# Layer boundaries of a four-layer graph attention kernel: maximum over TensorE, y in other pieces, a quarter of the casts on ScalarE

**Trace summary.** One profiled execution on the slowest core, in us unless ns is written; L12 is line 12 of the kernel. 1 busy time (PEld: TensorE's weight loads), 2 busy tenths in 40 slices (PEclk: granted clock), 3 DMA queues, 4 the chain that ended last, 5 costly groups with the idle time before them and its releaser, 6 DMA issues.

```text
span 3475.5 us, 59315 instructions
## 1 busy us (share of the span) xinstructions
PE 3277.6 (94%) x17981; PEld 2480.4 (71%) x17981; DVE 3228.0 (93%) x6665; ACT 1397.4 (40%) x2191; POOL 1546.2 (44%) x1284
## 2 busy tenths in 40 slices
PE   3999999999999799999799999999989999999998
PEld 3999999999999778888665555555545555555555
DVE  8898898988989799999899999999989999999998
ACT  2554454544545330000154444444435444444443
POOL 3000000000000030101297878778768777777776
PEclk8999999999999899999899999999999999999999
DMA  6887787877878433444222222222221222222220
GB/s 238 315 328 274 285 318 288 316 288 282 316 288 317 185 127 143 152 155 154 94 88 76 91 79 88 79 76 91 79 79 62 96 84 75 91 79 87 91 78 31
DMA packets 91641, 561.36 MB, mean 162 GB/s; under 512 B 10384, under 2 KB 19728, under 8 KB 25872
## 3 DMA queue, kind: packets, MB, share of 16 engines
q1 hardware_dynamic: 77888, 541.10, 41.6%
q10 hardware_dynamic: 13520, 17.44, 1.4%
HBM read 474.62 MB, written 71.30 MB: 157 GB/s over the span
## 4 chain that ended last, share of the span: by engine, by line
PE 52%; issue 17%; POOL 15%; DVE 13%; ACT 2%; DVEq 1%; POOLq 0%; ACTq 0%; DMA 0%
PE ps L721 17%; PE ps L759 13%; POOL split_lo L346 13%; PE ps L765 10%; DVE pair L940 4%; PE ps L775 3%; PE ps L773 3%; PE ps L772 3%; DVE split L940 3%; PE ps L639 2%; DVE bytes_in L813 1%; POOL xsums L331 1%; PE ps L741 1%; ACT split_hi L590 1%; POOL rstd L322 1%
## 5 line engine op out<-in xcount | busy, mean ns | idle before, releaser
L346 POOL TENSOR_TENSOR split_lo<-split,split_hi 128x512 fp32r<-128x512 f32 x1024 | 1289.6, 1287 | 335.1 <-ACT split_hi L590 332.7
L765 PE MATMUL ps<-full,y_full 128*128 128x512 f32 x2048 | 1047.6, 593 | 3.5 <-DVE full L940 3.5
L721 PE MATMUL ps<-y,pair 128*128 128x129 f32 x8192 | 996.3, 280 | 24.9 <-issue 16.1
L721 PEld LDWEIGHTS ps<-y,pair 128*128 128x128 f32 x8192 | 958.6, 195 | 36.1 <-issue 23.8
L590 ACT ACTIVATE split_hi<-split 128x512 fp32r<-128x512 f32 x1024 | 624.7, 628 | 827.0 <-DVE split L940 791.1
L772 PE MATMUL ps<-split_hi,y_split_r 128*128 128x512 f32 x1024 | 811.9, 793 | 0.0
L940 DVE SCALAR_TENSOR_TENSOR full<-ps,ccol,mask 128x512 f32<-128x512 f32 x1024 | 762.6, 745 | 22.2 <-PE ps L765 0.8
L940 DVE SCALAR_TENSOR_TENSOR split<-ps,ccol,mask 128x512 f32<-128x512 f32 x1024 | 760.6, 743 | 0.0
L940 DVE SCALAR_TENSOR_TENSOR pair<-w_rows,ccol,mask 128x512 f32<-128x512 f32 x1024 | 719.9, 760 | 3.5
L322 POOL TENSOR_TENSOR rstd<-spread,power 128x4 f32<-128x4 f32 x64 | 75.7, 1183 | 1370.3 <-DVE minus L1002 1370.3
L759 PE MATMUL ps<-bits_r,y_r 128*128 128x512 f32 x2048 | 472.0, 391 | 9.8 <-issue 5.9
(11 more groups left out here) (105 smaller groups left out, 1793.2 us busy)
## 6 DMA issues: line engine op xcount, KB each, us to landing
adj_in<-in_adj_dram SPq DMA_DIRECT2D x256, 1024.0 KB, 6.9
mask<-mask_scratch SPq DMA_DIRECT2D x192, 1024.0 KB, 4.8
mask_scratch<-mask SPq DMA_DIRECT2D x64, 1024.0 KB, 4.2
X<-Xnew ACTq DMA_DIRECT2D x48, 256.0 KB, 4.2
X<-in_x_dram SPq DMA_DIRECT2D x4, 1024.0 KB, 14.0
out_dram<-Xnew ACTq DMA_DIRECT2D x16, 256.0 KB, 2.2
arows<-in_L_gnn_a_dram ACTq DMA_DIRECT2D x1, 128.0 KB, 5.6
W<-in_L_gnn_W_fc_dram ACTq DMA_DIRECT2D x1, 64.0 KB, 7.4
```

The source lines that it names most:

```text
L346: nc.gpsimd.tensor_tensor(split_lo[:, c % RING, :], split[:, c % RING, :], split_hi[:, c % RING, :].bitcast(F32), ALU.subtract).then_inc(l ...
L721: mm = pe.matmul(sums0(slot)[:, t, 0:VC], pair[:, c % RING, b, t * P:(t + 1) * P], y[:, PB * m + 2 * c + b, :], start=False, stop=end and ...
L765: pe.matmul(to, y_full[:, c, :], full[:, c % RING, :], start=opens, stop=False, skip_group_check=True).then_inc(full_free, 1)
```

**Starting point.**

| what | value |
|---|---|
| time, median of 3 runs | 3475.91 us (3475.02 to 3477.38) |
| time of the profiled execution | 3477.3 us |
| span of the profiled execution | 3475.5 us, mean granted clock 0.977 |
| busy TensorE, VectorE, GpSimd, ScalarE | 94%, 93%, 44%, 40% of the span |
| casts of the mask in layer 1, VectorE | 1024, 386.1 us |
| matmuls of layer 1 on the mask, TensorE | 2048, 472.0 us |

**Task.**

```python
def layer(x, adj, W, b, a_src, a_dst, slope):
    H = x @ W + b                                    # layer 0: H = x
    e = leaky_relu((H @ a_src)[:, None] + (H @ a_dst)[None, :], slope)
    e = jnp.where(adj > 0, e, -9e15)
    return softmax(e, axis=1) @ H                    # layer 3: elu of this
...
x = layernorm(x + layer_l(x, adj, ...), axis=-1)     # l = 0, 1, 2, 3
```

**Patch.** The maximum over the partitions is no longer taken by GpSimd's `partition_all_reduce`. VectorE multiplies the identity by the column of partial maxima, TensorE multiplies that by ones, and VectorE reduces the result along the row. `y_full` is made in four parts, of which the later ones are made within the first superblock. The y of layer 1 is made in nine pieces (of 2, 2, 4, ..., 4 chunks) instead of sixteen, the raw products by VectorE in one instruction each instead of by ScalarE row by row, and most pieces within the first superblock. In layer 1 ScalarE casts every fourth chunk of the mask. The mean of layers 1 to 3 goes to another PSUM bank. The diff is cut to its core: declarations, the counts on semaphores of the mask loads and the loop over the superblocks of layer 1 on ScalarE are left out.

```diff
...
 RING = 8
 LAYERS = 4
 AHEAD = 1
+EVERY = 4
+CASTS = CHUNKS // EVERY
+PIECES = [2, 2] + [4] * 7
+STARTS = [sum(PIECES[:q]) for q in range(len(PIECES))]
 SLOPE = [0.01, None, 0.2, 0.2]
 EPS = 1e-5
 KAPPA = 8.0
...
 
         NAT = ps[:, 2:4, :].rearrange("p k (t e) -> p (k t) e", t=2)
         X_SUM = ps[:, 3, 0:1]
-        MEAN_BANK = 0
+        T_BANK = 5
+
+        def mean_bank(l):
+            return 4 if l else 0
+
         HAS_S = (0, 2, 3)
         s_before = {l: sum(S for k in HAS_S if k < l) for l in range(LAYERS)}
 
...
             return ((l - 2) * S + s) * NC + c
 
         def y_count(l, q):
-            return (l - 1) * S + q
+
+            return q if l == 1 else len(PIECES) + (l - 2) * S + q
+
+        def dve_casts(s, m):
+
+            return S * NC + (s * PARTS + m) * (CHUNKS - CASTS)
+
+        def act_casts(s, m):
+
+            return (s * PARTS + m) * CASTS
 
         block = ctx.enter_context(nc.Block())
 
...
 
                 pool.wait_ge(y_high_made, y_count(l, q + 1))
                 if l == 1:
-                    b = slice(TILES * q, TILES * (q + 1))
-                    nc.gpsimd.tensor_tensor(y1_r[:, b, 1, :], y1_raw[:, q % 2, :, :],
+                    n = 2 * PIECES[q]
+                    b = slice(2 * STARTS[q], 2 * STARTS[q] + n)
+                    nc.gpsimd.tensor_tensor(y1_r[:, b, 1, :], y1_raw[:, q % 3, 0:n, :],
                                             y1_r[:, b, 0, :].bitcast(F32), ALU.subtract).then_inc(y_made, 1)
                 else:
                     b = slice(2 * q, 2 * q + 2)
...
             for q in range(S // 2):
                 add_input(q)
             for l in range(LAYERS):
-                pool.wait_ge(tpart_made, l + 1)
-                nc.gpsimd.partition_all_reduce(tmax[:, :], tpart[:, :], P, RMAX).then_inc(tmax_made, 1)
                 if l:
-                    for q in range(S if l == 1 else AHEAD):
+                    for q in range(len(PIECES) if l == 1 else AHEAD):
                         low_values(l, q)
                 if l == 0:
                     for q in range(S // 2, S):
...
                 nc.scalar.activation(halves[:, m, t, :], ps[:, 4 + t, :].bitcast(U16), ACT.Copy)\
                     .then_inc(piece_kept, 1)
 
-            def high_values(l, q):
-
-                raw = y1_raw if l == 1 else y_split_raw
+            def high_values(q):
+
+                n = 2 * PIECES[q]
+                act.wait_ge(y_raw_made, q + 1)
+                nc.scalar.activation(y1_r[:, 2 * STARTS[q]:2 * STARTS[q] + n, 0, :], y1_raw[:, q % 3, 0:n, :],
+                                     ACT.Copy).then_inc(y_high_made, 1)
+
+            def high_split_values(l, q):
+
                 if q >= 2:
                     act.wait_ge(y_made, y_count(l, q - 1))
-                for t in range(0 if l == 1 else 1, TILES, 1 if l == 1 else 2):
+                for t in range(1, TILES, 2):
                     k = TILES * q + t
-                    to = raw[:, q % 2, t if l == 1 else t // 2, :]
-                    nc.scalar.activation(to[:, 0:DL], X[:, k, 0:DL], ACT.Identity, scale=vcol[:, k:k + 1])
-                v = vcol[:, TILES * q:TILES * (q + 1)]
-                if l > 1:
-                    v = v.rearrange("p (c b) -> p c b", b=2)[:, :, 1]
-                nc.scalar.activation(raw[:, q % 2, :, DL], v, ACT.Copy).then_inc(y_raw_made, 1)
+                    nc.scalar.activation(y_split_raw[:, q % 2, t // 2, 0:DL], X[:, k, 0:DL], ACT.Identity,
+                                         scale=vcol[:, k:k + 1])
+                v = vcol[:, TILES * q:TILES * (q + 1)].rearrange("p (c b) -> p c b", b=2)[:, :, 1]
+                nc.scalar.activation(y_split_raw[:, q % 2, :, DL], v, ACT.Copy).then_inc(y_raw_made, 1)
                 act.wait_ge(y_raw_made, y_count(l, q + 1))
-                to = y1_r[:, TILES * q:TILES * (q + 1), 0, :] if l == 1 else y_split_r[:, 2 * q:2 * q + 2, 0, :]
-                nc.scalar.activation(to, raw[:, q % 2, :, :], ACT.Copy).then_inc(y_high_made, 1)
+                nc.scalar.activation(y_split_r[:, 2 * q:2 * q + 2, 0, :], y_split_raw[:, q % 2, :, :], ACT.Copy)\
+                    .then_inc(y_high_made, 1)
+
+            def cast_chunk(s, k):
+
+                c = EVERY * k + EVERY - 1
+                if k % CASTS == 0:
+                    act.wait_ge(mask_loaded[k // CASTS], 16 * (s + 1))
+                act.wait_ge(pair_free, (S + s) * NC + c + 1)
+                bits = pairs[:, c // CHUNKS, :, c % CHUNKS, :, :].rearrange("p t i b -> p b t i")
+                nc.scalar.activation(bits_r[:, c % RING, :, :].rearrange("p b (t i) -> p b t i", t=TILES), bits,
+                                     ACT.Copy).then_inc(cast_made, 1)
 
             def make_diag(l, s):
 
...
                     sign_piece(0, 0)
                     for t in range(TILES):
                         keep_piece(0, 0, t)
+                if l == 1:
+                    high_values(0)
+                    high_values(1)
                 act.wait_ge(mean_summed, l + 1)
-                nc.scalar.activation(mean[:, :], ps[:, MEAN_BANK, 0:D], ACT.Copy).then_inc(mean_kept, 1)
+                nc.scalar.activation(mean[:, :], ps[:, mean_bank(l), 0:D], ACT.Copy).then_inc(mean_kept, 1)
                 if l == 0:
                     sign_piece(0, 1)
                     return
-                for q in range(S if l == 1 else AHEAD):
-                    high_values(l, q)
+                for q in range(AHEAD if l > 1 else 0):
+                    high_split_values(l, q)
 
             def keep_sums(l, s):
 
...
                     elu(s)
                 normalise(l, s)
 
+            def superblock1(s, first):
+
+                for k in range(PARTS * CASTS):
+                    cast_chunk(s, k)
+                    if first and k + 2 < len(PIECES):
+                        high_values(k + 2)
+                    if not first and k == 0:
+                        keep_sums(1, s - 1)
+                    if not first and k == 4:
+                        normalise(1, s - 1)
+
             def superblock(l, s, first, last):
 
                 for c in range(NC):
...
                 last.then_inc(x_summed, 1)
 
                 pe.wait_ge(xrows_made, l + 1)
-                of_mean = pe.matmul(ps[:, MEAN_BANK, 0:D], xrows[:, :], Wl[l][:, :] if l else ident[:, :],
+                if l:
+                    pe.wait_ge(mean_kept, l)
+                of_mean = pe.matmul(ps[:, mean_bank(l), 0:D], xrows[:, :], Wl[l][:, :] if l else ident[:, :],
                                     start=True, stop=l not in bias_rows)
                 if l in bias_rows:
-                    of_mean = pe.matmul(ps[:, MEAN_BANK, 0:D], ident[:, :], bias_rows[l][:, :],
+                    of_mean = pe.matmul(ps[:, mean_bank(l), 0:D], ident[:, :], bias_rows[l][:, :],
                                         start=False, stop=True)
                 of_mean.then_inc(mean_summed, 1)
                 if l > 1:
...
 
                 to = sumsT(s % 2)
                 for c in range(NC):
-                    if l > 1 and first and c == 0:
-                        pe.wait_ge(y_full_made, l - 1)
-                    if l == 1 and first and c % 2 == 0:
-
-                        pe.wait_ge(y_made, y_count(l, c // 2 + 1))
+                    if l > 1 and first and c % CHUNKS == 0:
+                        pe.wait_ge(y_full_made, (l - 2) * PARTS + c // CHUNKS + 1)
+                    if l == 1 and first and c in STARTS:
+
+                        pe.wait_ge(y_made, STARTS.index(c) + 1)
                     opens, ends = c == 0, c == NC - 1
                     if l == 1:
-                        pe.wait_ge(pair_made, (S + s) * NC + c + 1)
+                        if c % EVERY == EVERY - 1:
+                            pe.wait_ge(cast_made, act_casts(s, 0) + c // EVERY + 1)
+                        else:
+                            pe.wait_ge(pair_made, dve_casts(s, 0) + c - c // EVERY + 1)
                         for b in range(2):
                             for part in range(2):
                                 mm = pe.matmul(to, y1_r[:, 2 * c + b, part, :], bits_r[:, c % RING, b, :],
...
             def between(l):
 
                 dve.wait_ge(scored, (l + 1) * S)
-                nc.vector.tensor_reduce(tpart[:, :], scores[:, :, 1], AX.X, ALU.max).then_inc(tpart_made, 1)
-                dve.wait_ge(tmax_made, l + 1)
+                chain.then(nc.vector.tensor_reduce(tpart[:, :], scores[:, :, 1], AX.X, ALU.max))
+                dve.wait_ge(ident_made, 2)
+                nc.vector.tensor_scalar(tdiag[:, :], ident[:, :], tpart[:, 0:1], None, ALU.mult)\
+                    .then_inc(tdiag_made, 1)
+                dve.wait_ge(tparts_spread, l + 1)
+                chain.then(nc.vector.tensor_reduce(tmax[:, :], ps[:, T_BANK, 0:P], AX.X, ALU.max))
                 chain.then(nc.vector.tensor_scalar(tcol[:, :], scores[:, :, 1], tmax[:, 0:1], None, ALU.subtract))
```

(73 more changed lines are left out.)

**Estimate beforehand.** The prediction took TensorE to set the pace inside the layers, with steady blocks unchanged. Start -12, into layer 1 -7, its first block -5 and into layers 2 and 3 -9 sum to -33 us: 3443 us, range 3433 to 3454 us.

**Effect.** Change in run time: +0.29%.

The changed kernel takes 3488.03 us (median of 7 runs, 3483.47 to 3490.64) against 3476.57 us before (7 runs, 3475.02 to 3479.25). The ratio is 1.0029 with a 95% interval of 1.0018 to 1.0040, so it is slower by 0.3%. The profiled execution took 3488.03 us and has a span of 3485.9 us, 10.4 us more than before.

The account below looks back on a forecast made before the run.

Parts of the forecast that it names:

- The gains at the boundaries: Between layers: a shorter maximum and smaller first pieces give -7 us into layer 1, -4.5 us into each of layers 2 and 3.
- The start: Before layer 0's first matmul: tmax some 10 us earlier, and perhaps 2 us from less GpSimd work beside VectorE's constants; -12 us.
- the scores are ready near 22 us: At the start: first input at 8.4 us, then 64 products about 0.21 us apart.
- The first block of layer 1: Layer 1's first block, 37.98 us at VectorE's pace, falls to some 33 us with 48 casts and seven pieces; -5 us.
- The blocks of layers 2 and 3: No term for these blocks; y_full in parts counted only at the boundaries, about 1.1 us replacing 4.38 us.
- The way to a slower kernel that the forecast named: Layer 1: ScalarE waits for normalisation, next cast queued behind; TensorE loses 4 us in 15 blocks, 3503 us; slower: chance 0.03.

**Why the prediction was wrong.**

The forecast was 33 us less; the kernel took 11 us more. The main cause is that VectorE and GpSimd keep each other waiting when both work on data in SBUF (the on-chip memory that holds the tiles; PSUM, which takes the results of matmuls, is another), and the change put more of their work side by side. It cost 7.6 us at the start and 10.0 us in the first block of layer 1 (a block runs from the first matmul to the copy of its sums). Another 8.5 us were lost in the first blocks of layers 2 and 3, of which 4.3 us go with one long wait of the same kind. Against this stand 16.0 us gained at the three boundaries between the layers (from the last work of a layer to the first matmul of the next).

**The gains at the boundaries: right.** Forecast were -7 us into layer 1 and -4.5 us into each of the next two; the profile shows -7.5, -4.5 and -4.1 us. Into layer 2 the maximum over the partitions went from 5.1 to 1.7 us, GpSimd no longer paused behind it, and the spreading of w ended last. With the maximum over TensorE alone and all else but the place of GpSimd's additions as before, the boundaries still gave 4.1, 3.4 and 3.2 us.

**The start: the step that failed is that the scores are ready near 22 us.** The forecast let VectorE's 64 products, from which the scores come, follow each other at 0.21 us, a spacing that it took from a place where GpSimd was idle, and it read 13.32 us of "issue" in the chain of waits as time that GpSimd's maximum cost. The timeline says otherwise: beside GpSimd's additions the first fifteen products took 11.8 us, the other 49 took 12.9 us, they ended at 33.2 us, and GpSimd waited for them (its 13.41 us of idle time were ended by VectorE's partial maximum). So the term was not -12 us. It became +7.6 us, since the old maximum had stopped GpSimd until 34 us and again until 41.1 us, and in these pauses VectorE ran alone. Without it sixteen additions ran through and the products ended at 40.9 us; from the maximum to the first matmul it took 1.1 us less than before. With the additions held until the maxima were reduced, the products ended at 33.3 us, but the first matmul came back only from 74.5 to 72.8 us, because the additions and GpSimd's y behind them met the comparisons and constants instead. With the maximum over TensorE alone and the additions held until after the comparisons, it came at 68.0 us, and that kernel took 3468.45 us, 0.2% less than the kernel before. So the new way of the maximum costs the start about 1.1 us, and the rest is the place of GpSimd's work.

**The first block of layer 1: the step that failed is that it runs at VectorE's pace, with 48 casts and seven pieces of y at 1.2 us.** That added up VectorE's own work and left GpSimd's out. Each piece took 5.4 us (product 1.2, six casts 2.0, and 2.3 us in which a tiny copy waits for GpSimd to finish), while TensorE needs about 3.7 us for the four chunks of a piece (an eighth of a steady block of 29.9 us). The term was -5 us and measured +10.0 us. With all casts given back to VectorE, two casts more per piece made the median subtraction 0.65 us longer and the block 6.6 us longer, so casts on VectorE do hold up GpSimd. With y of layer 1 and its casts as before, the block took 36.95 us. The boundary ahead of it was 3.3 us longer, so 6.9 us remain as the net cost of this part of the change. The kernel took 3477.80 us, 10.2 us less than the changed one by the medians; the profiles differ besides by 4.3 us in layer 2, where the changed kernel's has the long wait. The block's 10.0 us are the largest single loss.

**The blocks of layers 2 and 3: left out of the sum.** The forecast counted `y_full` in parts as a gain without a price. Its later parts stand on VectorE within the first block, beside GpSimd's subtractions, and one copy of eight elements waited 6.55 us. With `y_full` in one piece the first blocks of both layers took 53.7 and 53.9 us instead of 57.8 and 55.5 us, and the boundaries were only 0.8 and 0.9 us longer. Without a long wait, as in three other profiles, both blocks take 55.5 us. VectorE is then busy throughout the block, 5.8 us of it with the parts of `y_full`, while before it had 1.1 us to spare in layer 3's first block; that it sets the pace there fits this, but was not tested apart. So the split costs more than it brings, by 0.7 to 0.9 us in each layer, and by 4.3 us more where the copy waits.

**The way to a slower kernel that the forecast named did not come about.** It was that ScalarE's casts wait behind the normalisation; the steady blocks of layer 1 are 29.91 us before and after.

Not settled is how often a small copy of `y_full` waits long. It did in one of four profiles of kernels that have these parts (6.55 us, elsewhere 0.26 us at most). The 7 us between the lowest and highest run of the changed kernel would fit such an event in some executions, but that was not shown, and 25 runs of the kernel before, which has no such copies, range over 7.0 us too.

**What to carry to other kernels.**

A slow step on GpSimd can be useful as a pause: before it is removed, look at what VectorE does during it, and put GpSimd's next work on purpose where VectorE works on PSUM or waits. Where both engines work on data in SBUF, add their times instead of taking the longer one. And an idle time labelled "issue" in a chain has to be looked up in the timeline, which names what ended it, before it is counted as a cost.

**What the runs showed of the hardware.**

Some instructions of VectorE and GpSimd excluded each other, for whole runs of instructions. A copy of eight elements per partition that takes 0.17 us alone took 2.3 us in five of the seven turns of layer 1's first block and once, in layer 2, 6.55 us; two multiplications of 128x128 took 7.00 us beside GpSimd's y of layer 0 and 0.47 us without. In the other direction, a GpSimd subtraction of 1024 elements per partition took 5.43 us (median) beside six casts and a product, and 7.41 us at most. The last of them, with VectorE idle until just before its end, took 2.36 us:

```profile
1257.41 2.36 POOL L378 TENSOR_TENSOR y_r<-y_raw,y_r 128x1024 fp32r<-128x1024 f32 x1
```

VectorE's weights from PSUM were not held up: in layer 2 they took 0.74 us each beside GpSimd's subtractions.

The Trainium skill, page "SBUF — State Buffer", section "SBUF: two separate sides", says that VectorE in a two-port mode, or with two inputs in SBUF, and GpSimd share one pair of ports as an exclusive lock, and that the loser waits for the whole instruction. The rows agree that one stands still. They differ on the length: in 6.55 us GpSimd ran at least five instructions in a row, none of them longer than 1.3 us.

GpSimd's `partition_all_reduce` had a price on both sides before the change: into layer 1 about 5.5 us passed between the end of the partial maximum and its own start, and 6.7 us between its end and the next subtraction, though that one's input was there 2.2 us earlier. The trace of the kernel before has a `MODIFY_POOL_CONFIG` in GpSimd's queue ahead of both (durations min/median/max in ns, then first and last start in us):

```profile
L383 POOLq MODIFY_POOL_CONFIG  x2: 5/5/5, 1204.2 to 1204.2; - x2
L354 POOLq MODIFY_POOL_CONFIG  x2: 83/83/83, 1210.7 to 1210.7; - x2
```

From there it is 6.2 us to the maximum and 6.7 us to the subtraction; the kernel after has this instruction only at 1.3 us. The Trainium skill, page "GPSIMD Engine Reference", section "Instruction dispatch", gives about 6 us for the first call after new code is loaded, which is near both.
